# Ten 128x128 by 256-column products without a reader in every attention step of a one-core transformer kernel

### What does this kernel compute?

```python
h = _layernorm(x, ln1_g, ln1_b)
q, k, v = jnp.split(h @ w_qkv + b_qkv, 3, axis=-1)          # 16 heads of 8
scores = jnp.einsum('bqhd,bkhd->bhqk', q, k) / np.sqrt(DK)
attn = jax.nn.softmax(scores, axis=-1)
o = jnp.einsum('bhqk,bkhd->bqhd', attn, v).reshape(B, S, D)
x = x + o @ w_o + b_o
...                                                          # layer norm, top 2 of 8 experts
# whole block:
x = x + 0.5 * ffn(layernorm(x));  x = x + retention(layernorm(x));  x = x + 0.5 * ffn(layernorm(x))
```

### What was edited?

In every attention step TensorE gets ten matmuls of a 128x128 stationary tile (a slice of `kp`) and 256 columns of `qp`, both fp32r, with the whole array's rows and columns: six ahead of the first half's transposed scores (not in the first step of a chunk, nor in step 3 of chunk 2, where the upper half of bank 4 holds another result) and four ahead of the second half's. They write the upper halves of PSUM banks 4 and 5, which nothing reads. They take no new wait and no new semaphore.

```diff
             @staticmethod
+            def keep_clock(e, bank, many):
+                for _ in range(many):
+                    e.matmul(ps[:, bank, SEQ:2 * SEQ], kp[:, 0, 0:P], qp[:, 0, 0:SEQ], start=True, stop=True)
+
+            @staticmethod
             def steps(e, n, c, ahead):
                 for s in range(8):
                     e.wait_ge(f["smax"].sem, f["smax"](n, 2 * s + 2))
...
                         PeFfn.scores(e, n, s + 1, 0)
                     elif ahead:
                         PeFfn.head_t(e, n + 1)
+                    if s and not (c == 2 and s == 3):
+                        PeFfn.keep_clock(e, 4, 6)
                     PeFfn.scores_t(e, n, s, 0)
                     if s:
                         PeFfn.values(e, n, s - 1, 1)
...
                         e.wait_ge(f["hT"].sem, f["hT"](n + 1, 1))
                         PeFfn.query_key(e, n + 1, 0, 1)
+                    PeFfn.keep_clock(e, 5, 4)
                     PeFfn.scores_t(e, n, s, 1)
                     if s:
                         PeFfn.out_t(e, n, s - 1)
```

### What did one profiled run look like?

The page is one execution under the profiler, slowest core; times in us unless marked ns, Lnnn a source line. Parts: engine busy times, 40 slices in busy tenths (PEclk is TensorE's granted clock), DMA queues, the critical chain, the costliest instruction groups (busy, mean ns, idle before and its releaser), DMA issues.

```text
span 1192.2 us, 17432 instructions
## 1 busy us (share of the span) xinstructions
PE 972.8 (82%) x5814; PEld 681.1 (57%) x5814; DVE 649.2 (54%) x1642; ACT 505.5 (42%) x1074; POOL 333.6 (28%) x450
## 2 busy tenths in 40 slices
PE   5988889889769585899999977898888879679590
PEld 2444445444759574687887865444444444568590
DVE  4656565454434353788788863646556464334262
ACT  3453532433437352355555543443343433336370
POOL 2000102130051315556566663010101320050505
PEclk9686955766879786799899988776787875888795
DMA  8400000010022212111111101200000000022222
GB/s 312 150 1 1 1 0 7 12 33 1 23 69 71 57 50 64 36 37 36 37 36 37 37 1 52 108 1 1 1 1 1 18 12 23 10 68 56 69 57 75
DMA packets 50904, 49.49 MB, mean 42 GB/s; under 512 B 7424, under 2 KB 43904, under 8 KB 50560
## 3 DMA queue, kind: packets, MB, share of 16 engines
q1 hardware_dynamic: 46720, 39.98, 11.4%
q0 software_dynamic: 4096, 8.40, 2.3%
HBM read 25.67 MB, written 14.29 MB: 34 GB/s over the span
## 4 chain that ended last, share of the span: by engine, by line
PE 61%; DVE 17%; issue 8%; another core or an unknown queue 5%; ACT 4%; POOL 3%; DMA 1%; DVEq 0%; POOLq 0%; ACTq 0%
PE ps L1223 13%; PE ps L1343 7%; PE ps L1353 7%; PE ps L1202 5%; PE ps L1183 4%; PE ps L1157 3%; DVE msp L632 3%; PE ps L1259 3%; PE ps L1410 3%; PE ps L1436 2%; PE ps L1424 2%; DVE swap L878 2%; PE ps L1233 2%; ACT hi L971 1%
## 5 line engine op out<-in xcount | busy, mean ns | idle before, releaser
L999 ACT ACTIVATE pt<-ps 128x1024 f32<-128x1024 f32 x128 | 131.0, 1024 | 235.4 <-PE ps L1202 222.2
L632 DVE TENSOR_REDUCE msp<-ps 128x4 f32<-128x1024 f32 x128 | 156.5, 1224 | 82.7 <-PE ps L1183 70.3
L1223 PE MATMUL ps<-pt,vaug 128*32 128x256 f32 x1024 | 192.2, 512 | 0.0
L1067 ACT ACTIVATE hid<-ps,ws 128x128 f32<-128x128 f32 x368 | 105.3, 370 | 81.4 <-PE ps L1343 56.5
L1343 PE MATMUL ps<-hTe,ws 128*128 128x128 f32 x736 | 111.2, 300 | 24.8 <-DVE ws L812 12.5
L1353 PE MATMUL ps<-ws,hid 128*128 128x128 f32 x736 | 108.4, 295 | 25.6 <-ACT hid L1067 25.0
L1343 PEld LDWEIGHTS ps<-hTe,ws 128*128 128x128 f32 x736 | 100.5, 212 | 29.2 <-issue 25.2
L1353 PEld LDWEIGHTS ps<-ws,hid 128*128 128x128 f32 x736 | 99.2, 209 | 28.6 <-ACT hid L1067 27.8
L1223 PEld LDWEIGHTS ps<-pt,vaug 128*32 128x32 f32 x1024 | 62.4, 134 | 68.8 <-issue 51.4
L512 POOL DMA_INDIRECT rows<-os,sidx x64 | 62.4, 974 | 121.2 <-DMA os<-osb 101.2
L1202 PE MATMUL ps<-qm,kp 32*128 32x256 f32 x512 | 77.8, 388 | 20.4 <-ACT pt L999 9.9
(11 more groups left out here) (152 smaller groups left out, 1745.0 us busy)
## 6 DMA issues: line engine op xcount, KB each, us to landing
wpack<-in_wmoe SPq DMA_DIRECT2D x2, 4112.0 KB, 14.4
xt<-xs SPq DMA_DIRECT2D x92, 64.0 KB
os<-osb SPq DMA_DIRECT2D x92, 64.0 KB
swap<-qr SPq DMA_DIRECT2D x32, 128.0 KB
swap<-kr SPq DMA_DIRECT2D x32, 128.0 KB
xs<-zrow SPq DMA_DIRECT2D x2, 1472.0 KB, 16.9
decay<-in_c_decay SPq DMA_DIRECT2D x1, 1536.0 KB, 10.4
rw_in<-in_rwvg SPq DMA_DIRECT2D x1, 1024.0 KB, 5.8
```

The source lines that it names most:

```text
L632: e.tensor_reduce(msp[:, s % 2, :, 64 * pr + AUG:64 * pr + AUG + 33:32].rearrange("p q j -> p j q"), ps[:, score_banks(2 * s + pr), :].rea ...
L999: e.activation(pt[:, u % 2, :, :], ps[:, 2:4, :], ACT.Exp, scale=float(DK) ** -0.5).then_inc(f["pexp"].sem, 1)
L1067: e.activation(hid[:, t % 2, i, :], ps[:, t % 2, i * P:(i + 1) * P], ACT.Relu, bias=ws[:, k % 3, WB1 + i:WB1 + i + 1]).then_inc(m["hid"].s ...
L1223: last = e.matmul(ps[32 * j:32 * j + 32, 4, 0:SEQ], vaug[:, 2 * bb + k, 4 * g + j, :], pt[:, u % 2, jj, k * SEQ:(k + 1) * SEQ], start=(k = ...
```

### How fast was the old version?

| | before |
|---|---|
| median of 3 runs | 1194.23 us |
| profiled execution, own time / span | 1193.97 us / 1192.2 us |
| mean granted TensorE clock | 0.794 |
| TensorE matmul busy | 972.8 us (82%) |
| VectorE busy | 649.2 us (54%) |
| ScalarE busy | 505.5 us (42%) |
| GpSimd busy | 333.6 us (28%) |
| chain that ended last, by engine | PE 61%, DVE 17%, issue 8% |

### What happened to the run time?

New time over old: 1.0154, so slower.

With the stand-ins (the ten added products of a step, whose results nothing reads) the kernel takes 1211.08 us (median of 10 runs, 1198.06 to 1218.35), the kernel before 1191.25 us beside it; ratio 1.0154, 95% interval 1.011 to 1.0198. The forecast was 1178 us: the kernel became slower instead of faster. A ratio here is taken from the runs near the fastest of each kernel, and the kernel before scatters with its granted clock (in one comparison from 1152.44 us at 0.838 to 1185.33 us at 0.799), so a ratio can differ from that of the medians.

A forecast was written before the change was run, and what follows sets the result against it. TensorE was taken to bound attention steps at 1.2 GHz and to alternate with VectorE at 2.4 GHz. Steps falling from 406 to 389 us (6 x 9.8 + 58 x 5.7), 17 us less, gave 1178 us, range 1140 to 1218.

The forecast's parts named there:

- TensorE can be occupied throughout and still be left at 1.2 GHz: Attention steps: heads' products use only 32 rows or columns; a fuller array might bring 2.4 GHz soon after each turn.
- Some 33 of 64 steps now run at 7.5 us: Attention steps before the change: 33 at 7.5 us and 31 at about 5.1, 406 us together, to become 389.
- Short gaps, and steps where VectorE has layer-norm work, hide a quarter or more: Attention steps at 2.4 GHz: part of the added time is hidden, so a mean step takes 5.7 us against 5.1.
- Ten products were put at 1.2 us at 2.4 GHz and 2.3 at 1.2 GHz: Added time per attention step, from 0.12 or 0.23 us for each product of 256 columns.
- The step at 1.2 GHz: Attention step at the low clock: all 2.3 us of added products on the path, about 9.8 us a step.
- Half a step to one step a chunk at the low clock: In each of eight attention chunks this much stays low: 6 steps at 9.8 us and 58 at 5.7, 389 us.
- The two losses in the sum: Attention steps that lengthen: those staying low go from 7.5 to 9.8 us, those already high from 5.1 to 5.7.
- strongest way to the slower side: Clock falls in the turns' waits, returns after two or three steps: 41 us more, 1235 us; slower by over 1%: 0.24.

### Why was the prediction wrong?

The main cause: the ten added full-array products (the stand-ins, 256 columns each) run alone on TensorE, in series with the step's own work. They lengthen a plain step, one without layer-norm or expert work, by 1.29 us at 2.4 GHz (4.73 to 6.02) and by 3.07 us at 1.2 GHz (7.50 to 10.57). The higher clock that they bring does not repay that. Of 48 inner steps (1 to 6 of each chunk's 0 to 7) 33 instead of 12 ran wholly at 2.4 GHz, and together the 48 still took 345.3 us instead of 330.8, which is all of the change's 13.2 us in span: 14 steps at 1.2 GHz gained 16.4 us, the eight steps 1, at 1.2 GHz too, lost 13.0, and the 26 that had the higher clock before, wholly or in part, lost 18.0. The strongest evidence for the series is a kernel with the same ten products in the same places cut to 32 rows, so that they run beside others: in one comparison it took 1180.26 us and the change 1209.41, with granted clocks of 0.840 and 0.858 and the kernel before at 1188.44.

- "TensorE can be occupied throughout and still be left at 1.2 GHz", and added products bring the clock back: right in direction. The clock of the attention rose from 0.72 and 0.74 to 0.90 and 0.86. The reason that the prediction suggested, that the heads' products fill too little of the array, is not borne out: ten products of 32 rows, which is what the scores have, brought the clock to 0.83 and 0.84 in the attention in their first profile, and five of 128 rows to 0.74 and 0.76.
- "Some 33 of 64 steps now run at 7.5 us": this is the step that failed. All but six of them were to come down to 5.7 us, a gain of 27 x 1.8 = 49 us. Only 14 steps at 1.2 GHz made a gain, and it was 16.4 us. First, too many could not gain. A chunk's first step took 5.5 to 5.8 us before and after, mostly at 1.2 GHz in both; the last step with the turn, 23.5 to 27.9 us before and 23.5 to 26.1 after, gave next to nothing; and the steps 1 ran at 1.2 GHz still, in whole or in part, in seven of eight chunks. Second, each gained less: the 12 of the 14 that came to run wholly at 2.4 GHz went from 7.94 to 6.55 us, 1.39 each instead of 1.8, because a mean step at 2.4 GHz with the products takes 6.46 us and not 5.7.
- "Short gaps, and steps where VectorE has layer-norm work, hide a quarter or more": this is how the sum came to 5.7 us, 5.1 and half of the added 1.2 (the words say a quarter or more, the sum takes half). The 12 inner steps wholly at 2.4 GHz took 5.57 us before, not 5.1, and the 11 that ran wholly at 2.4 GHz in both traces grew by 0.78 us and not 0.6. Plain steps went from 4.73 to 6.02 us: two waits of 0.18 us on TensorE were filled, but the batches of six and four hold TensorE for 0.90 and 0.67 us, 1.57 and not 1.2. Steps with layer-norm work went from about 5.8 to 6.5, so that about half was hidden there: the six products of the first half come ahead of the scores that VectorE reduces next and delay it by 0.68 us, which the whole step shows (5.93 to 6.61); the four of the second half stand behind those scores and fit into the wait for VectorE, which shrank from 1.38 to 0.53 us.
- Ten products were put at 1.2 us at 2.4 GHz and 2.3 at 1.2 GHz. The price of one more product was right (0.118 and 0.214 us, from a kernel with five in each step, whose plain steps take 5.43 and 9.50 us); but the first five cost 0.11 and 0.93 us more than that. At 1.2 GHz scores and transposed scores started 0.59 to 0.67 us apart before; now the first stand-in alone starts 0.72 us behind the scores. The Trainium skill, "TensorEngine Tiling (Array Packing)", in Key Properties, says that a change of tiling mode drains TensorE; the fixed part of the price agrees in direction, and no run here shows a drain by itself. The step at 1.2 GHz was forecast at 9.8 us and takes 10.57.
- Half a step to one step a chunk at the low clock was forecast, and this nearly held: step 1 took 8.6 to 10.6 us in seven of eight chunks, and 3 steps were wholly at 1.2 GHz. The two losses in the sum came out near, too: six steps 2.3 us longer, or 14 us, against the 13.0 of the eight steps 1; and 31 steps 0.6 us longer, or 19 us, against 18.0. The second is in part luck, as 12 steps lost 0.83 us each and the 14 mixed ones 0.57. In a second trace of the change the steps 1 lost 11.1 us and the other forty 10.7, where they had lost 1.6. The forecast's strongest way to the slower side, a clock that returns only after two or three steps, is not what happened here.
- None of three ways to leave stand-ins out beat the kernel before. Without them in steps 0 and 1 the kernel took 1218.27 us (ratio 1.0444, 1.027 to 1.0619), with plain steps of 10.6 us where the low clock lasted into those that have them; with them in steps 0 and 1 alone 1194.45 us (1.0277, 1.0158 to 1.0395), as the clock fell again by step 6 in all eight chunks; with five in each step 1214.88 us (1.0428, 1.0316 to 1.0541), as 20 of 48 steps stayed at 1.2 GHz and took 9.5 us each where plain. They ran beside a kernel before of 1172.27 us and not beside the change, so that how they compare with the change itself is not shown.

What stays open: why the clock rises later with five stand-ins than with none (behind step 1 it rose in step 2 in five of eight chunks before the change, with five in one of eight, in one trace of each); whether the full products would cost less if all ten stood behind the scores that VectorE reduces, which no run tried; and whether 32-row stand-ins beat the kernel before, since one comparison gave a ratio of 1.0097 and the other 0.9934, with medians of 1171.78 against 1172.27 and 1180.26 against 1188.44 us.

### What carries over to other kernels?

A product added to keep the clock is paid at either clock, here most dearly where the clock was still low (3.07 us a step against 1.29); set that price, measured from the step's length, against what a step gains from the clock, and count only the steps that the clock shortens. Ask whether the added product can run beside the step's own, on rows of the array that these leave free, before asking how many are wanted. A wait in one engine's timeline is room only for work that stands behind the result that the other engine needs: here, in a layer-norm step, four products behind it fitted into the wait, and six ahead of it did not.

### What did the runs show of the hardware that was not expected?

- The clock's return did not need all rows of the array: with 32-row stand-ins the granted clock was 0.853 and 0.840 in two profiles, with as many full ones 0.862 and 0.858, with none 0.794, with five full ones 0.804. A step's granted clock was 0.50 or 1.00 or, where it changed within the step, between. The Trainium skill, "TensorE: Matmul & The Clock Gate", in the section on the clock gate, names the same two levels, 1.2 and 2.4 GHz; this trace agrees.
- Small products on different rows overlapped across batches. The 32-row stand-in at 110.23 us starts ahead of the second pair of scores at 110.44, which comes before it in the program. So what is said ahead of the prediction, that all instructions of an engine run in program order, does not hold for these records. The Trainium skill, "TensorE: Matmul & The Clock Gate", in Part 2 (step by step), says that matmuls stay in program order and only weight loads are pulled ahead; these records differ, for products on different rows. The Trainium skill, "TensorEngine Tiling (Array Packing)", in Key Properties, says that different tiles of the array can run in parallel; the trace agrees, with a plain 2.4 GHz step only 0.27 us longer (5.00 against 4.73) for ten products.
